# Ranks of a pair behind the products of TensorE's unit, read one unit later; odd pairs ranked backwards over summed marks

### What does this kernel compute?

```python
def gnn(x, adj, ...):
    h = layer_norm(x, gamma, beta)
    conv = (adj @ h) @ W_rel + b_rel + h @ W_root
    return x + relu(conv)
def ffn(x, Wg, bg, W1, b1, W2, b2):            # E = 8 experts, hidden 256, top 2
    _, idx = top_k(x @ Wg + bg, 2)
    mask = one_hot(idx, 8).sum(-2)
    h = gelu(einsum('td,edh->teh', x, W1) + b1)
    y = einsum('teh,ehd->ted', h, W2) + b2
    return einsum('ted,te->td', y, mask)
x = x + gnn(layernorm(x), adj, ...)
x = x + ffn(layernorm(x), ...)
```

### Which lines change?

`ranks` of a pair moves behind `products` in TensorE's unit, and VectorE reads the ranks in the next unit instead of the same one. Even pairs rank forwards over the graphs, odd pairs backwards; the all-ones matmuls of a pair work on the sum of its one-hots and the last pair's (`hot_sum`, made by VectorE), so that one matmul per graph closes the last pair and opens this one. `counts` as a step of its own stays only for the two tables, as one matmul over one graph. VectorE's copy of the second layer norm's means goes to ScalarE, and `coefs` goes between the two halves of `stats2`.

```diff
--- before.py
+++ after.py
@@ -140,6 +140,11 @@
     return 0 if c < FREE7 else c % 2
 
 
+def last_graph(pair):
+
+    return 0 if pair % 2 else 2 * UB - 1
+
+
 def wide_chunks(c):
 
     return sum(tiles(i) == CJ for i in range(c + 1))
@@ -227,7 +232,8 @@
         w1 = sb("w1", [P, PB])
         w2 = sb("w2", [P, PB])
         code = sb("code", [P, PB])
-        onehot = sb("onehot", [P, PB, NG], BF16)
+        onehot = sb("onehot", [P, 2, PB, NG], BF16)
+        hot_sum = sb("hot_sum", [P, PB, NG], BF16)
         rank_m = sb("rank_m", [P, PB, NG])
         pos = sb("pos", [P, 4, PB], U32)
 
@@ -349,6 +355,7 @@
         s_gx = sem("scaled_gates_ready")
         s_top = sem("top2_step")
         s_hot = sem("onehot_ready")
+        s_sum = sem("onehot_sum_ready")
         s_rank = sem("ranks_in_psum")
         s_rread = sem("ranks_read")
         s_cnt = sem("counts_in_psum")
@@ -535,6 +542,7 @@
 
             def stds2(n):
                 act.wait_ge(s_bn2, n + 1)
+                act.activation(row[:, n % ROWS_DEEP, :, E + MEAN], st2[:, n % 2, :, 1], ACT.Copy)
                 act.activation(std2[:, n % 2], st2[:, n % 2, :, 2], ACT.Sqrt, bias=eps1[:, 0:1], scale=1.0 / P)\
                     .then_inc(s_std2, 1)
 
@@ -758,10 +766,6 @@
                 if b == UB - 2:
                     last.then_inc(s_bn2, 1)
 
-            def means2(n):
-                dve.wait_ge(s_bn2, n + 1)
-                dve.tensor_copy(row[:, n % ROWS_DEEP, :, E + MEAN], st2[:, n % 2, :, 1])
-
             def rstds2(n):
                 dve.wait_ge(s_std2, n + 1)
                 dve.reciprocal(row[:, n % ROWS_DEEP, :, E + RSTD], std2[:, n % 2]).then_inc(s_rstd2, 1)
@@ -840,8 +844,8 @@
 
 
 
-                dve.wait_ge(s_cnt, EARLY_PAIRS)
-                dve.tensor_tensor(cnt_e[:, :], ps_r[:, 0], wide_base, ALU.subtract).then_inc(s_te, 1)
+                dve.wait_ge(s_cnt, 1)
+                dve.tensor_tensor(cnt_e[:, :], ps_r[:, last_graph(EARLY_PAIRS - 1)], wide_base, ALU.subtract).then_inc(s_te, 1)
                 yield
                 dve.wait_ge(s_te, 1)
                 dve.tensor_scalar(full_i[:, :], cnt_e[:, :], C.bit_length() - 1, None, ALU.logical_shift_right)\
@@ -892,13 +896,18 @@
 
                 dve.wait_ge(s_top, TOP_STEPS * pair + TOP_STEPS)
                 if pair > 0:
-                    dve.wait_ge(s_cnt, pair)
-                dve.tensor_tensor(onehot[:, :, :], tab[:, None, T_CODE:T_CODE + NG].to_broadcast([P, PB, NG]),
+                    dve.wait_ge(s_rank, pair)
+                dve.tensor_tensor(onehot[:, pair % 2], tab[:, None, T_CODE:T_CODE + NG].to_broadcast([P, PB, NG]),
                                   code[:, :, None].to_broadcast([P, PB, NG]), ALU.is_equal).then_inc(s_hot, 1)
+
+            def sum_of_marks(pair):
+                if pair > 0:
+                    dve.wait_ge(s_hot, pair + 1)
+                    dve.tensor_tensor(hot_sum[:, :, :], onehot[:, 0], onehot[:, 1], ALU.add).then_inc(s_sum, 1)
 
             def ranks_of_own(pair):
                 dve.wait_ge(s_rank, pair + 1)
-                dve.tensor_tensor(rank_m[:, :, :], ps_r, onehot[:, :, :], ALU.mult).then_inc(s_rread, 1)
+                dve.tensor_tensor(rank_m[:, :, :], ps_r, onehot[:, pair % 2], ALU.mult).then_inc(s_rread, 1)
 
             def positions(pair):
                 dve.wait_ge(s_rread, pair + 1)
@@ -922,8 +931,8 @@
                 def settled():
                     dve.wait_ge(s_tb, steps)
 
-                dve.wait_ge(s_cnt, PAIR_UNITS)
-                step(dve.tensor_tensor(cnt[:, :], ps_r[:, 0], late_base[:, :], ALU.subtract))
+                dve.wait_ge(s_cnt, 2)
+                step(dve.tensor_tensor(cnt[:, :], ps_r[:, last_graph(PAIR_UNITS - 1)], late_base[:, :], ALU.subtract))
                 yield
                 settled()
                 step(dve.tensor_scalar(cnt_up[:, :], cnt[:, :], float(P - 1), None, ALU.add))
@@ -1092,6 +1101,7 @@
                         next(choice, None)
                         next(early, None)
 
+                ranked = (n - 7) // 2 if n % 2 and n >= 7 else None
                 if 2 <= n < UNITS + 2:
                     products_copied(n - 2)
                 if 4 <= n:
@@ -1101,6 +1111,8 @@
                     for b in range(0, UB, 2):
                         stats1(n, b)
                         some(1)
+                if ranked is not None:
+                    ranks_of_own(ranked)
                 for b in range(UB):
                     if 3 <= n:
                         x1(n - 3, b)
@@ -1114,28 +1126,26 @@
                     chunk_normed(0)
                 if n == 0:
                     fold_weights()
+                if ranked is not None:
+                    positions(ranked)
                 if n < UNITS:
                     rstds1(n)
                 some(1)
+                if placing:
+                    sum_of_marks(pair)
                 for b in range(0, UB, 2):
                     if 3 <= n:
                         stats2(n - 3, b)
                     some(1)
-                if n < UNITS:
-                    coefs(n)
+                    if b == 0 and n < UNITS:
+                        coefs(n)
                 some(1)
                 if n == UNITS:
                     chunk_normed(1)
-                if 3 <= n:
-                    means2(n - 3)
                 if n in (4, 5):
                     w1_low(2 * n - 8)
                     w1_low(2 * n - 7)
                 some(1)
-                if placing:
-                    ranks_of_own(pair)
-                    next(early, None)
-                    positions(pair)
                 if n == 0:
                     fold_root()
                 if n == 1:
@@ -1151,6 +1161,7 @@
             def last_pairs():
                 yield from top2(PAIR_UNITS - 2)
                 mark(PAIR_UNITS - 2)
+                sum_of_marks(PAIR_UNITS - 2)
                 yield
                 ranks_of_own(PAIR_UNITS - 2)
                 yield
@@ -1161,6 +1172,7 @@
                 yield
                 yield from top2(PAIR_UNITS - 1)
                 mark(PAIR_UNITS - 1)
+                sum_of_marks(PAIR_UNITS - 1)
                 yield
                 ranks_of_own(PAIR_UNITS - 1)
                 yield
@@ -1176,6 +1188,8 @@
 
             products_copied(UNITS - 1)
             low_part(0)
+            ranks_of_own(PAIR_UNITS - 3)
+            positions(PAIR_UNITS - 3)
             rstds2(UNITS - 3)
             for b in range(UB):
                 x1(UNITS - 2, b)
@@ -1193,8 +1207,6 @@
                     stats2(n, b)
                     steps(1)
             steps(4)
-            means2(UNITS - 2)
-            means2(UNITS - 1)
             b2_of(0)
             b2_of(1)
             for c in range(4, CHUNKS + 4):
@@ -1279,24 +1291,31 @@
 
             def ranks(pair):
 
+                if pair > 0:
+                    pe.wait_ge(s_rread, pair)
+                    if pair == EARLY_PAIRS:
+                        pe.wait_ge(s_te, 1)
+                    done = last_graph(pair - 1) if pair == EARLY_PAIRS else None
+                    rest = slice(0 if done != 0 else 1, PB if done != PB - 1 else PB - 1)
+                    pe.matmul(ps_r[:, rest], tri_rest[:, :], onehot[:, (pair - 1) % 2, rest], start=False, stop=False,
+                              skip_group_check=True)
                 pe.wait_ge(s_hot, pair + 1)
-                if pair == EARLY_PAIRS:
-                    pe.wait_ge(s_te, 1)
-                last = pe.matmul(ps_r, tri[:, :], onehot[:, :, :], start=False, stop=False, skip_group_check=True)
+                pe.matmul(ps_r, tri[:, :], onehot[:, pair % 2], start=False, stop=False, skip_group_check=True)
+                if pair > 0:
+                    pe.wait_ge(s_sum, pair)
                 for b in range(PB - 1):
-                    m = PB - 1 - b
-                    last = pe.matmul(ps_r[:, b + 1:PB], ones[:, :], onehot[:, b:b + 1].to_broadcast([P, m, NG]),
+                    here, later = (b, slice(b + 1, PB)) if pair % 2 == 0 else (PB - 1 - b, slice(0, PB - 1 - b))
+                    hot = onehot[:, 0, here:here + 1] if pair == 0 else hot_sum[:, here:here + 1]
+                    last = pe.matmul(ps_r[:, later], ones[:, :], hot.to_broadcast([P, PB - 1 - b, NG]),
                                      start=False, stop=False, skip_group_check=True)
                 last.then_inc(s_rank, 1)
 
             def counts(pair):
 
                 pe.wait_ge(s_rread, pair + 1)
-                pe.matmul(ps_r, tri_rest[:, :], onehot[:, :, :], start=False, stop=False, skip_group_check=True)
-                for b in range(1, PB):
-                    last = pe.matmul(ps_r[:, 0:b], ones[:, :], onehot[:, b:b + 1].to_broadcast([P, b, NG]),
-                                     start=False, stop=False, skip_group_check=True)
-                last.then_inc(s_cnt, 1)
+                b = last_graph(pair)
```

(13 more changed lines are left out.)

### What does the profiler show before the change?

The page is one execution under the profiler, slowest core; times in us unless marked ns, Lnnn a source line. Parts: engine busy times, 40 slices in busy tenths (PEclk is TensorE's granted clock), DMA queues, the critical chain, the costliest instruction groups (busy, mean ns, idle before and its releaser), DMA issues.

```text
span 463.2 us, 13362 instructions
## 1 busy us (share of the span) xinstructions
PE 442.8 (96%) x3766; PEld 418.3 (90%) x3766; DVE 340.1 (73%) x1485; ACT 368.0 (79%) x982; POOL 279.2 (60%) x294
## 2 busy tenths in 40 slices
PE   7989999999999999999999999999999999999992
PEld 4878888888887888999999999999999999999992
DVE  4699999999999988989755656655655665665651
ACT  5887787888787787977778788788788788788781
POOL 0005777777777676367777776664664664564663
PEclk9999999999999999999999999999999999999997
DMA  9965766676455372566667667566666566666640
GB/s 249 302 156 155 228 199 192 197 217 201 146 148 165 127 219 77 169 209 200 213 229 239 217 218 237 196 226 230 207 224 226 198 229 207 201 226 206 203 161 0
DMA packets 89399, 90.88 MB, mean 196 GB/s; under 512 B 12440, under 2 KB 73378, under 8 KB 89328
## 3 DMA queue, kind: packets, MB, share of 16 engines
q1 hardware_dynamic: 80096, 72.76, 50.5%
q0 software_dynamic: 9088, 17.07, 11.6%
q10 hardware_dynamic: 144, 0.21, 0.2%
HBM read 30.53 MB, written 22.66 MB: 115 GB/s over the span
## 4 chain that ended last, share of the span: by engine, by line
PE 61%; DVE 27%; issue 4%; ACT 3%; POOL 1%; DMA 1%; POOLq 0%; ACTq 0%; DVEq 0%
PE bank L1347 26%; PE bank L1333 17%; DVE row L748 5%; PE bank L1328 4%; PE bank L1310 3%; PE bank L1249 3%; DVE pr L718 3%; DVE st L725 3%; DVE st L756 2%; PE bank L1230 1%; ACT gz L546 1%; PE bank L1267 1%; POOL out_rows L522 1%; PE bank L1288 1%; DVE onehot L896 1%
## 5 line engine op out<-in xcount | busy, mean ns | idle before, releaser
L522 POOL DMA_INDIRECT out_rows<-x_adj,out_ids x156 | 153.1, 981 | 90.4 <-issue 45.7
L513 POOL DMA_INDIRECT rows_by_group<-row,pos x128 | 125.3, 979 | 87.4 <-DVE pos L906 47.6
L619 ACT ACTIVATE gT<-bank,wbuf 128x256 f32<-128x256 f32 (+1 forms) x368 | 132.2, 442 | 46.1 <-PE bank L1333 28.1
L1347 PE MATMUL bank<-wbuf,gT 128*128 128x128 f32 x1248 | 154.4, 275 | 0.7 <-ACT gT L619 0.7
L1347 PEld LDWEIGHTS bank<-wbuf,gT 128*128 128x128 f32 x1248 | 146.8, 192 | 1.3 <-ACT gT L619 1.1
L1333 PE MATMUL bank<-xsT,w1buf 128*128 128x256 f32 x768 | 106.1, 286 | 0.6 <-issue 0.6
L1333 PEld LDWEIGHTS bank<-xsT,w1buf 128*128 128x128 f32 x768 | 94.6, 188 | 0.9 <-issue 0.8
L1066 DVE TENSOR_TENSOR xsT<-bank,xsT 128x256 fp32r<-128x256 f32 x64 | 27.1, 423 | 84.9 <-ACT xsT L609 84.9
L601 ACT ACTIVATE wbuf<-experts 128x386 f32 (+1 forms) x92 | 55.7, 605 | 0.0
L546 ACT ACTIVATE gz<-x_adj,bias,rstd 128x128 f32<-128x128 f32 x128 | 52.4, 481 | 0.5 <-DVE bias L738 0.5
L1028 DVE TENSOR_SCALAR xs<-rows 128x128 f32<-128x128 f32 x156 | 48.7, 351 | 0.0
(11 more groups left out here) (148 smaller groups left out, 607.1 us busy)
## 6 DMA issues: line engine op xcount, KB each, us to landing
w1buf<-w_hl SPq DMA_DIRECT2D x64, 256.0 KB
wbuf<-experts SPq DMA_DIRECT2D x64, 193.0 KB
wbuf<-experts SPq DMA_DIRECT2D x28, 321.0 KB
rows<-rows_by_group SPq DMA_DIRECT2D x64, 132.0 KB
x_adj<-in_x SPq DMA_DIRECT2D x32, 256.0 KB, 3.6
x_adj<-in_adj SPq DMA_DIRECT2D x32, 256.0 KB, 4.0
rows_by_group<-pad_rows SPq DMA_DIRECT2D x14, 264.0 KB, 4.3
out_rows<-x_adj,out_ids POOLq DMA_INDIRECT x156, 2.6
```

The source lines that it names most:

```text
L513: pool.indirect_dma_start(rows_dram, bass.IndirectOffsetOnAxis(ap=pos[:, pair % 4, g:g + 1], axis=0), row[:, r, b, E:E + ROW], None).then_ ...
L522: pool.indirect_dma_start(out, bass.IndirectOffsetOnAxis(ap=out_ids[:, c % IDBUFS, j:j + 1], axis=0), ob[:, m, j], None, bounds_check=TOKE ...
L619: last = act.activation(gT[:, t, s, h, 0:size], ps_h[t][s][:, h, 0:size], ACT.Gelu, bias=wbuf[:, m, s, B1 + h:B1 + h + 1])
L1347: last = pe.matmul(ps_y[t][:, j], gT[:, t, s, h, j * P:(j + 1) * P], wbuf[:, m, s, HID + h * P:HID + (h + 1) * P], start=s + h == 0, stop= ...
```

### How long did it take before?

| | us |
|---|---|
| time, median of 3 runs | 465.26 (465.15 to 465.27) |
| the profiled execution's own time | 465.08 |
| its span in the profile | 463.2 |
| busy over the span: PE, DVE, ACT, POOL | 442.8, 340.1, 368.0, 279.2 |
| busy in 100 to 150 us (units): PE, DVE, ACT, POOL | 48.14, 47.86, 40.24, 37.93 |
| busy in 200 to 250 us (chunks): PE, DVE, ACT, POOL | 49.84, 37.85, 38.55, 36.92 |

### What was expected?

VectorE was taken to set the pace in the units, TensorE to be full in the chunks. Savings of 3.6 us in the units and 1 us in the chunks, 4.6 us together, gave 460.8 us, range 458.3 to 463.6.

### What happened to the run time?

Run time went down by 0.56%.

| | before | after |
|---|---|---|
| time, median | 465.26 us (465.05 to 465.30, 6 runs) | 462.46 us (462.29 to 462.88, 6 runs) |
| ratio after / before | | 0.9944 (95%: 0.9933 to 0.9954) |
| profiled span | 463.2 us | 460.6 us |
| one pair of units, from one copy of products to the second next (mean of eight, from about 62 us) | 10.42 us | 10.27 us |
| the two units of a pair | 5.49 and 4.94 us | 4.69 and 5.58 us |

A forecast was written before the change was run, and what follows sets the result against it.

The forecast's parts named there:

- VectorE's wait of 0.46 us per pair: Stage of units: VectorE waits for TensorE's products, 0.46 us per pair; with ranks behind the products this wait should go.
- a pair take 10.15 us: Stage of units: a pair, 10.45 us before, should take about 10.15 us, 0.3 us less.
- ScalarE's copies: Stage of units: ScalarE gets two copies of means, 0.2 us each, and had about 20% idle.
- The 0.45 us of the ranks: TensorE, just ahead of the products: a pair's rank matmuls form a stretch of 0.45 us.
- Some twelve pairs: Stage of units: 0.3 us saved in each of some twelve pairs, 3.6 us in all.
- VectorE's own work stays, plus 0.1 us per pair: Stage of units: two copies of 0.23 us leave VectorE, a sum of 0.38 us or less comes; +0.1 us per pair.
- One microsecond among the chunks: Stage of chunks, TensorE full: six blocks, 2.7 us, become three of nine and one single matmul, about 1.7 us; gives 1 us.
- GpSimd's slower pace and the later scatter: Stage of units: rows scatter later, GpSimd needs 10.3 us per pair, close to the pace; eight row buffers should hide it.

### Why was the prediction right in its direction and too high in its gain?

**The main cause.** The kernel is faster because the rank matmuls no longer stand in front of the products in TensorE's unit. VectorE, full in the stage of units, waited there once per pair, 0.46 us; with the order alone put into the old kernel (ranks and counts behind the products, ranks read a unit later, nothing else) that wait came down to 0.15 us per pair (1.2 us in all, over eight pairs), a pair of units from 10.42 to 9.99 us, and the kernel to 459.37 us, 6.05 us less than the old one beside it. With the ranks put back ahead in the changed kernel, and the later read kept, the wait was 1.2 us per pair and the time 473.88 us, 8.5 us more than the old one: so it is the place of the ranks, and not the later read. (That the loss is so large comes in part from the block itself, which there stops inside for the marks and their sum and took 0.96 us to the transposes behind it, against 0.47 us in the old kernel.) The seven matmuls fewer per pair gained nothing in the units.

**Where the rest of that gain went.** The change gave only 2.8 us, since two of its smaller parts cost some 3 us (459.33 us with both undone, against 462.46 us).
- The copy of the second layer norm's means, moved to ScalarE, stands ahead of the square root and holds up the chain from the second statistics over root, normalisation, transposes and products back to VectorE. It delays the root by 0.12 us (its start at 123.53, the root's at 123.65 us). Moved behind the next normalisation, it gave back 0.10 us per pair (461.37 us), all in the short unit of the pair; moved back to VectorE, as much (461.55 us).
- `coefs`, VectorE's two small operations for the next normalisation's bias and scale, stands between the halves of the second statistics: it delays those statistics by 0.14 us, and in the long unit it leaves two dependent steps of top2 back to back, which costs 0.12 us there. With coefs put back, a pair took 10.12 instead of 10.27 us, 0.07 us of it in the short unit and 0.08 us in the long one, so not all of the two delays reaches the pair.
- With both undone the kernel took 459.33 us, as with the order alone, and a pair 10.04 us. What was left of the change beside the order, the sum, the merged matmuls and the copy on ScalarE out of the way, costs 0.05 us per pair; which of the three does was not tested.

**What stands next.** With the order alone TensorE's matmuls filled the eight pairs, 79.91 of 79.91 us as the profile models them, and about three quarters of the chain of waits from 60 to 145 us lay on TensorE. GpSimd was at its limit too: it scattered the rows of a pair in 10.15 us, more than the 9.99 us of a pair, and its first scatter of a pair fell back from 1.30 us behind the end of the positions (second pair) to 2.70 us (eleventh). In the old and in the changed kernel that lag stayed at 0.81 or 0.82 us from the fourth pair to the eleventh. VectorE was not seen waiting for the scatters in these kernels; what a longer stage would do was not run.

ScalarE takes its instructions in the order of the program, and the root of the second statistics comes before the normalisation. So in the changed kernel an earlier `coefs` could not start the normalisation earlier: the operation that computes the bias ran from 122.94 to 123.09 us, and the normalisation that reads it started at 123.84 us, behind the root. With both parts undone the two came level: bias and root started at 121.11 us, the normalisation at 121.31 us. The Trainium skill, "PSUM — Partial Sum Buffer", section "Engine vs sequencer instructions", says that the queues of ScalarE and VectorE are strictly first in, first out; the trace agrees: with the bias there from 123.09 us, ScalarE stood still for 0.21 us until 123.53 us, waiting for the second statistics, whose copy and root came first in its order.

The Trainium skill, "Perfetto Trace Analysis", section "Optimizing Scalar/DVE Operations", says that with VectorE saturated "offloading some work to Scalar (or even GPSIMD) may make sense". Here VectorE was busy 79.17 us and ScalarE 66.88 us of the 83.38 us of eight pairs before, and the offloaded copy still cost 0.10 us per pair against leaving it on VectorE, as it stood in ScalarE's order where the chain passes. Behind the normalisation it took that back, but gained nothing over leaving it on VectorE either: a pair took 10.17 us both ways.

**The prediction, step by step.**
- That the ranks, and TensorE's wait for the marks ahead of them, held up the products and that VectorE's wait of 0.46 us per pair was the thing to win: right.
- That this wait would go and a pair take 10.15 us: too much. It fell to 0.21 us and the pair to 10.27 us. The step that failed was to charge ScalarE's copies nothing because ScalarE was about 20% idle; idle on average is not idle where the chain passes. The move of `coefs` was not priced at all.
- The working of that pair: 10.45 us for the pair before should be 10.42, and 0.46 us of wait less 0.1 us of work is 0.36 us, where 0.3 was taken. The 0.45 us of the ranks was read from a block of counts among the chunks; a ranks block ahead of the products took 0.47 us, so that reading held.
- "Some twelve pairs": 14 are ranked in the units. The 2.2 us won there are 14 times 0.16 us, where the forecast had 12 times 0.3 us; a count set too low hid a part of the gain set too high.
- That VectorE's own work stays, plus 0.1 us per pair: it stayed, and the 0.1 was a little high. Its busy time over eight pairs was 79.17 us before and 79.44 us after, 0.03 us per pair more; the sum took 0.27 us each, not 0.38.
- What the order gives by itself is 0.43 us per pair, near the 0.46 us of the wait. But only 0.31 us of it is the wait. The rest, about 0.1 us, is VectorE's busy time, 9.90 us per pair before and 9.80 us with the order alone, for the same instructions; why they took less is not shown.
- One microsecond among the chunks: too much. The profile of after shows 0.5 us. The stretch from the first expert matmul to the last group took 262.78 to 263.91 us in the six kernels with the merged matmuls, against 263.26 us before, so that even 0.5 us is not firm. A ranks block was priced by its matmuls, about 0.55 us, but one of them took 0.97 us: its marks and their sum were late, and the block waited inside for both.
- GpSimd's slower pace and the later scatter: they did not bind. Between 60 and 165 us its one long wait for positions was 1.8 us, before and after alike. But the worry had its pace about right (10.3 us forecast, 10.15 us measured with the order alone): a pair of 9.99 us already outran it.

### What carries over to other kernels?

When an engine is full, look for the one wait it still has, and take out of the releaser's order whatever stands ahead of the work it waits for; how many matmuls that detour holds matters less than where it stands. Then read the chain again before adding the small improvements: a cheap instruction moved to a less busy engine is free only off the chain, and moving independent work away from between two dependent steps exposes the time from one to the other. Try such parts one at a time; here the order alone was worth twice the whole.

### What had not been expected of the hardware

Two dependent small VectorE operations (64 elements per partition in, the second waiting for the first's semaphore) with nothing between them started 0.24 us apart in the changed kernel, at 123.42 and 123.66 us. With both small parts undone, two independent operations stood behind the first, and the next one started after 0.13 us (120.98 and 121.11 us). From the first half of the second statistics to the next unit's copy of products the same instructions took 1.33 us in the one and 1.21 us in the other. The long unit as a whole was 0.08 to 0.10 us longer with the two back to back.
